# Loading the first expert blocks beside the end of layer 0, and other weights later

### What is the reference?

```python
xn = layernorm(x)
x = x + attn0(xn) + ffn0(xn)        # attn0: query projection, norms, a gated fast-weight MLP of 4 heads
xn = layernorm(x)
x = x + attn1(xn) + ffn1(xn)        # attn1: 16-head softmax attention; ffn1: ternary weights

def ffn0(u):                        # 16 routed experts, top 2, and 2 shared ones
    s = softmax(u @ centroids.T)
    topk_vals, topk_idx = top_k(s, 2)
    g = sum(one_hot(topk_idx, 16) * topk_vals[..., None], axis=-2)
    xe = einsum('bsd,eod->bseo', u, Wr) + br
    return u + einsum('bse,bseo->bso', g, xe) + (einsum('bsd,eod->bso', u, Ws) + sum(bs)) / 2

def ffn1(u):
    delta = 0.7 * mean(abs(w))
    return u @ (where(w > delta, 1, where(w < -delta, -1, 0)) * alpha).T + bias
```

### What was edited?

The tiles of layer 0 are reordered, so that weight slot 0 lies on `wq_b`, slot 1 on `w0_b` and `w2_b`, and the first four `xg` buffers on `xtok`. GpSimd issues the first four gathers and the first two weight loads ahead of the fence at the end of layer 0, once those tiles are read for the last time. SyncE loads the ternary weights after block 3, and the attention weights at every second block from 12 to 58 instead of every third from 0 to 69. The conversions follow: VectorE's sums of the ternary weights start 12 blocks later, as do the ternary values, and ScalarE scales the attention weights at blocks 24 to 70.

```diff
+        p("ws_b", [128, G, 1024], BF16)
+
+        p("skip0", [128, 10], F32)
+        p("skip1", [128, 2], F32)
         p("wq_b", [128, G, 1024], BF16)
         p("w0_b", [128, 4, 2, 512], BF16)
         p("w2_b", [128, 4, 2, 512], BF16)
         p("w1_b", [128, 4, 4, 256], BF16)
-        p("ws_b", [128, G, 1024], BF16)
         p("xt", [128, XR, 1024], F32)
+        p("sg", [128, 2, 1024], BF16)
         p("xtok", [128, 4, 1024], BF16)
...
-    e.wait_ge(K.wcast, 16 * NE)
...
+def pool_gather(K, e, i):
+    b = block_at(i)
+    if i >= 6:
+        e.wait_ge(K.p_tg, i - 5)
+    e.indirect_dma_start(out=K.xg[:, i % 6, :], out_offset=None, in_=K.xnd[:, :],
+                         in_offset=bass.IndirectOffsetOnAxis(ap=K.inv[:, b:b + 1], axis=0)).then_inc(K.xg_in[i % 6], 16)
+
+
+def pool_weights(K, e, i, last):
+    b = block_at(i)
+    wait(e, K.p_y, i - NS + 1)
+    e.indirect_dma_start(out=K.wsl[:, i % NS, :], out_offset=None, in_=K.wb[:, :],
+                         in_offset=bass.IndirectOffsetOnAxis(ap=K.widx[:, b:b + 1], axis=0),
+                         bounds_check=last, oob_is_err=False).then_inc(K.wl[i % NS], 16)
+
+
+def pool_first_blocks(K, e, last):
+
+    e.wait_ge(K.p_tn, NT)
+    for j in range(4):
+        e.wait_ge(K.xn_st[j], 16 * NT // 4)
+    e.wait_ge(K.i_in, 16)
     for i in range(4):
-        gather(i)
+        pool_gather(K, e, i)
+    e.wait_ge(K.wcast, 16 * NE)
+    e.wait_ge(K.v_rt, 1)
+    e.wait_ge(K.p_q, 4 * NCH)
+    pool_weights(K, e, 0, last)
+    e.wait_ge(K.p_h, 8 * NCH)
+    pool_weights(K, e, 1, last)
+
+
+def pool_blocks(K, e, last):
     for i in range(NB):
-        weights(i)
+        if i >= 2:
+            pool_weights(K, e, i, last)
         if i + 4 < NB:
-            gather(i + 4)
+            pool_gather(K, e, i + 4)
 
 
 def sp_blocks(K, e):
+
+    e.wait_ge(K.p_y, 4)
     for kg in range(G):
         e.dma_start(out=K.xn[:, kg, 0:2048].bitcast(F32), in_=K.wfT[kg * 128:(kg + 1) * 128, :]).then_inc(K.wf_in, 16)
     for i in range(NB):
-        if i % 3 == 0 and i < 72:
-            m = i // 3
+        if i % 2 == 0 and 12 <= i < 60:
+            m = (i - 12) // 2
+            e.wait_ge(K.p_y, i)
             wait(e, K.a_wg, m - 7)
             e.dma_start(out=K.xn[:, m % 8, 2048:4096].bitcast(F32),
                         in_=K.wqkv[m // 3 * 128:(m // 3 + 1) * 128, m % 3 * 1024:m % 3 * 1024 + 1024]).then_inc(K.wg_in[m % 8], 16)
...
                 m = e.matmul(out=K.pb[2 * (i % 2) + half][:], lhsT=K.xgT[:, i % 4, kg, :], rhs=K.wsl[:, i % NS, kg * 1024 + half * 512:kg * 1024 + half * 512 + 512],
                              start=(kg == 0), stop=(kg == G - 1))
         m.then_inc(K.p_y, 1)
-        if i == 20:
+        if i == 32:
             e.wait_ge(K.v_ab, 1)
             e.matmul(out=K.pb[6][:, 0:1], lhsT=K.onesf[:], rhs=K.wfabs[:, 8:9], start=True, stop=True).then_inc(K.p_ab, 1)
 
...
         e.wait_ge(K.p_y, i + 1)
         wait(e, K.y_st[i % 4], 16 * (i // 4))
         e.copy(out=K.yb[:, i % 4, :], in_=K.pbH[i % 2][:]).then_inc(K.a_y, 1)
-        if i % 3 == 2 and i < 74:
-            m = i // 3
+        if i % 2 == 0 and 24 <= i < 72:
+            m = (i - 24) // 2
             e.wait_ge(K.wg_in[m % 8], 16 * (m // 8 + 1))
             wait(e, K.wg_st[m % 2], 16 * (m // 2))
             e.activation(out=K.wg[:, m % 2, :], in_=K.xn[:, m % 8, 2048:4096].bitcast(F32), func=AF.Copy, bias=0.0, scale=K.gp[:, m // 3:m // 3 + 1]).then_inc(K.a_wg, 1)
...
         e.wait_ge(K.p_tg, i + 1)
         wait(e, K.p_y, i - 3)
         e.tensor_copy(out=K.xgT[:, i % 4].rearrange("p g t -> p (g t)"), in_=K.pb[4 + i % 2][:].bitcast(BF16)).then_inc(K.v_tg, 1)
-        if i == 4:
+        if i == 16:
             e.wait_ge(K.wf_in, 16 * G)
-        if 4 <= i < 12:
-            e.tensor_reduce(out=K.wfabs[:, i - 4:i - 3], in_=weight(i - 4), axis=AX.X, op=ALU.add, apply_absolute_value=True)
-        if i == 12:
+        if 16 <= i < 24:
+            e.tensor_reduce(out=K.wfabs[:, i - 16:i - 15], in_=weight(i - 16), axis=AX.X, op=ALU.add, apply_absolute_value=True)
+        if i == 24:
             e.drain()
             e.tensor_reduce(out=K.wfabs[:, 8:9], in_=K.wfabs[:, 0:8], axis=AX.X, op=ALU.add).then_inc(K.v_ab, 1)
-        if i == 24:
+        if i == 36:
             e.wait_ge(K.p_ab, 1)
             e.tensor_scalar(out=K.dcol[:, 0:1], in0=K.pb[6][:, 0:1], scalar1=0.7 / (1024.0 * 1024.0), scalar2=None, op0=ALU.mult)
             e.tensor_scalar(out=K.dcol[:, 1:2], in0=K.pb[6][:, 0:1], scalar1=-0.7 / (1024.0 * 1024.0), scalar2=None, op0=ALU.mult)
             e.drain()
-        if 24 <= i < 40 and i % 2 == 0:
-            kg = (i - 24) // 2
+        if 36 <= i < 52 and i % 2 == 0:
+            kg = (i - 36) // 2
             e.tensor_scalar(out=K.tern[:, kg, :], in0=weight(kg), scalar1=K.dcol[:, 0:1], scalar2=None, op0=ALU.is_gt)
             e.tensor_scalar(out=K.ttmp[:], in0=weight(kg), scalar1=K.dcol[:, 1:2], scalar2=None, op0=ALU.is_lt)
             e.drain()
...
 
 def pool_program(K, e):
     pool_setup(K, e)
+    last = e.to_reg(NE * 128 - 1)
+    pool_first_blocks(K, e, last)
     fence(K, e, 0)
-    pool_blocks(K, e)
+    pool_blocks(K, e, last)
     fence(K, e, 1)
     pool_combine(K, e)
     fence(K, e, 2)
```

More of the change, by code:

```diff
@@ L137, in alloc @@
         p("fh", [128, 4, 4], F32)
-        p("sg", [128, 2, 1024], BF16)
         p("gT", [20, T], BF16)
@@ L706, in dve_layer0 @@
         token(4 * NCH - 4 + t)
[L711 to L726, removed]
-    for i in range(4):
-        gather(i)
+def pool_gather(K, e, i):
[15 more added lines that the diff above has]
+    e.wait_ge(K.i_in, 16)
+    for i in range(4):
+        pool_gather(K, e, i)
[6 more added lines that the diff above has]
+def pool_blocks(K, e, last):
     for i in range(NB):
-        weights(i)
+        if i >= 2:
+            pool_weights(K, e, i, last)
         if i + 4 < NB:
-            gather(i + 4)
+            pool_gather(K, e, i + 4)
 def sp_blocks(K, e):
+    e.wait_ge(K.p_y, 4)
     for kg in range(G):
```

### What did one profiled run look like?

The page is one execution under the profiler, slowest core; times in us unless marked ns, Lnnn a source line. Parts: engine busy times, 40 slices in busy tenths (PEclk is TensorE's granted clock), DMA queues, the critical chain, the costliest instruction groups (busy, mean ns, idle before and its releaser), DMA issues.

```text
span 2631.4 us, 45201 instructions; the slowest of 8 cores (2601.4 to 2631.4 us)
## 1 busy us (share of the span) xinstructions
PE 2227.3 (85%) x14062; PEld 1145.0 (44%) x14306; DVE 1223.8 (47%) x2349; ACT 1537.8 (58%) x1587; POOL 528.8 (20%) x494
## 2 busy tenths in 40 slices
PE   0227999998658889847799999999999999999999
PEld 0223444444224445423364444444445555555457
DVE  3335333334212321169955565655555555554634
ACT  1454333333112223256539999999988888888972
POOL 2431111111114444243201111111111111111110
PEclk9999999999879999979999999999999999999999
DMA  9666787878597787688623211212123232222235
GB/s 190 228 216 73 128 136 137 144 136 138 181 306 255 232 276 214 200 259 284 233 77 77 53 41 46 55 37 58 45 50 82 55 77 63 78 62 63 71 106 195
DMA packets 165199, 352.40 MB, mean 134 GB/s; under 512 B 60759, under 2 KB 77143, under 8 KB 161134
## 3 DMA queue, kind: packets, MB, share of 16 engines
q1 hardware_dynamic: 113774, 197.30, 24.3%
q0 software_dynamic: 36224, 124.93, 23.9%
q10 hardware_dynamic: 14976, 27.27, 2.7%
HBM read 396.56 MB, written 123.81 MB: 198 GB/s over the span
## 4 chain that ended last, share of the span: by engine, by line
PE 70%; DMA 12%; DVE 6%; issue 4%; ACT 4%; DVEq 3%; SPq 1%; POOL 1%; ACTq 0%; POOLq 0%
PE pbH L1201 15%; PE pbH L1189 10%; PE pbH L1150 9%; PE pbH L765 7%; DMA wsl<-wb,widx 7%; PE pbH L1174 5%; PE pbH L1162 4%; PE pbH L576 4%; PE pbH L616 4%; DMA xt<-x 4%; PE pbH L605 4%; PE pbH L620 2%; ACT sexp L1254 2%; DVE x1r L916 1%; PE pbH L1154 1%
## 5 line engine op out<-in xcount | busy, mean ns | idle before, releaser
L1254 ACT ACTIVATE sexp<-pbH,ebs 128x1024 bf16<-128x1024 f32 x1024 | 1071.8, 1114 | 166.8 <-PE pbH L1189 138.4
L1201 PE MATMUL pbH<-sexp,va 128*128 128x512 bf16 x1899 | 497.6, 379 | 9.4 <-DVE raw L1325 1.1
L765 PE MATMUL pbH<-wsl,xgT 128*128 128x512 bf16 x1242 | 304.9, 397 | 67.5 <-DMA wsl<-wb,widx 62.2
L1189 PE MATMUL pbH<-qx,kx 64*128 64x512 bf16 x2048 | 316.0, 381 | 15.9 <-ACT sexp L1254 14.5
L778 ACT CAST yb<-pbH 128x1024 bf16<-128x1024 f32 x80 | 81.0, 1012 | 337.1 <-PE pbH L765 326.6
L1150 PE MATMUL pbH<-xn,wqk_b 128*128 128x256 bf16 x2048 | 268.6, 275 | 2.6 <-SPq L238 2.2
L1201 PEld LDWEIGHTS pbH<-sexp,va 128*128 128x128 bf16 x2048 | 193.8, 98 | 143.9 <-issue 12.2
L1330 DVE RECIPROCAL rec<-rec 128x128 f32<-128x128 f32 x256 | 241.1, 943 | 7.0 <-DMA rec<-raw 7.0
L1150 PEld LDWEIGHTS pbH<-xn,wqk_b 128*128 128x128 bf16 x2048 | 180.9, 98 | 119.0 <-issue 100.0
L765 PEld LDWEIGHTS pbH<-wsl,xgT 128*128 128x128 bf16 x1280 | 126.0, 101 | 214.4 <-issue 93.0
L801 DVE COPY xgT<-pbH 128x1024 bf16<-128x1024 bf16 x80 | 55.3, 691 | 326.1 <-PE pbH L752 310.9
(11 more groups left out here) (192 smaller groups left out, 2669.0 us busy)
## 6 DMA issues: line engine op xcount, KB each, us to landing
xt<-x SPq DMA_DIRECT2D x64, 512.0 KB, 6.5
wb<-Wr POOLq DMA_DIRECT2D x16, 2048.0 KB, 23.2
yd<-yb ACTq DMA_DIRECT2D x80, 256.0 KB
x1d<-xt SPq DMA_DIRECT2D x32, 512.0 KB, 17.7
x1p<-x1d SPq DMA_DIRECT2D x32, 512.0 KB
x1f<-x1r SPq DMA_DIRECT2D x32, 512.0 KB, 4.5
xr<-x1f SPq DMA_DIRECT2D x64, 256.0 KB
rec<-raw SPq DMA_DIRECT2D x128, 128.0 KB, 2.2
```

The source lines that it names most:

```text
L765: m = e.matmul(out=K.pb[2 * (i % 2) + half][:], lhsT=K.xgT[:, i % 4, kg, :], rhs=K.wsl[:, i % NS, kg * 1024 + half * 512:kg * 1024 + half ...
L1189: m = e.matmul(out=K.pb[2 * (t % 3) + half][:], lhsT=K.kx[rows, u % 2, lay, jb * 128:(jb + 1) * 128], rhs=K.qx[rows, u % 2, lay, c * TC:(c ...
L1201: m = e.matmul(out=K.pb[6][:], lhsT=K.va[:, (u // 2) % 2, jb, u % 2, 64 * h:64 * h + 128], rhs=K.sexp[:, t % 4, half * 512:half * 512 + 51 ...
L1254: e.activation(out=K.sexp[:, t % 4, :], in_=K.pbH[t % 3][:, 0:1024], func=AF.Exp, bias=K.ebs[:, u % 2, 4 * h + c:4 * h + c + 1]).then_inc( ...
```

### How long did it take before?

| what | us |
|---|---|
| timed runs | 2645.19, 2823.75, 2868.53 |
| median of the timed runs | 2823.75 |
| the profiled execution's own time | 2633.3 |
| its span (slowest core) | 2631.4 |
| spans of the 8 cores in it | 2601.4 to 2631.4 |
| PE, ACT, DVE busy | 2227.3, 1537.8, 1223.8 |
| matmuls of the expert blocks, busy | 304.9 |
| PE idle before them, most of it for `wsl` | 67.5 |

### What was predicted before the run?

The prediction took the start of the expert blocks to be bound by weight transfers, TensorE waiting on them. It took 30 + 8 - 12 = 26 us off 2645 us, giving 2619 us, range 2585 to 2648.

### What happened to the run time?

Run time went down by 0.72%.

| | before | after |
|---|---|---|
| median of 7 timed runs, us | 2642.98 | 2621.71 |
| lowest of them, us | 2629.45 | 2615.22 |
| ratio, 95% interval | | 0.9928, 0.99 to 0.9956 |
| profiled execution: slowest span, us | 2631.4 | 2613.4 |
| profiled execution: mean span of the 8 cores, us | 2621.2 | 2597.9 |

By the ratio the kernel became about 0.7% faster, 19 us of 2640. In some executions the cores of one die show a lower clock and the time is up to several per cent longer (the 2823.75 and 2868.53 us ahead of the prediction); the medians above count them, all ratios and mean spans here leave them out.

A forecast was written before the change was run, and what follows sets the result against it.

The forecast's parts named there:

- The start: First expert blocks: the other two weight loads, 4 MB, land near 720 us instead of 750, 30 us off the path.
- the second wait: After the first two expert blocks: the 23.78 us wait should lose about 8 us, having less traffic beside it.
- the load of 35.85 us: After layer 0's last store: the chain waits 35.85 us for expert weights up to 749.9, then runs two blocks.
- The idle time at layer 0's end: Before 700 us: the DMA share of 0.28 to 0.40 has room for four gathers and two weight loads, about 5 MB.
- 12 us given back in the middle: Later expert blocks: attention weights in 48 blocks instead of 72, plus ternary weights, add 1 us to some 12 weight waits.
- the late loads as a gain: Start of expert blocks: 4 MB of ternary weights and the first attention weights leave the queue behind the early loads.
- the sum of 26: Whole kernel: 30 us at the first loads plus 8 at the second wait minus 12 later, from 2645 to 2619 us.

### Why was the prediction right, and which of its terms were not what they seemed?

The time was forecast at 2619 us, a gain of 26; the kernel came to 2621.71, ratio 0.9928, a gain of 19. The main cause is that four token gathers and two of the four first expert weight loads, 5.24 MB, were moved into the DMA engines' idle time at the end of layer 0. With this part alone the kernel took 2616.01 us, ratio 0.9934, which is the whole gain; with the late ternary and attention weights alone it took 2631.95 us, ratio 0.9995. That the forecast time lies within 3 us of the measured one is in part luck: it starts from 2645 us, where the gain of 19 is one of 2640, and takes off 7 us too much.

**The start, 30 us because the third and fourth weight loads land near 720 us instead of 750, and 8 at the second wait: right as a sum.** On core 4 the third block started at 717.0 us instead of 750.2 and the fourth at 724.7 instead of 763.2. In the mean of the cores the fourth block was done 33.6 us earlier and the eighth 37.5, where the prediction had 38. But the two parts of the change make it together: the early loads alone are 24.5 us ahead at the eighth block, and putting 8 MB of other weights off behind the first transfers brings the other 13. The prediction did not separate them. (It also read the load of 35.85 us as a wait ahead of two blocks; it was the third block's load, and the first two ran within it, from 729.0 and 739.5 us. The sum does not hang on that.) It priced the weights alone: in the kernel before TensorE waited 14.1 us (mean of the cores) for gathered tokens ahead of the first block, and not at all after. The early gathers and the early weight loads were not tried one by one, so how they share the 21 us by which the first block comes earlier is not shown.

**The idle time at layer 0's end is free: right, by a narrow margin.** The DMA share there went from 0.28 to 0.92. On core 4 the median landing of the last loads of `x` went from 4.1 to 20.4 us, and in the chain of waits the last token's load appears with 17.65 us. Yet layer 0's last addition came at 696.3 us instead of 695.8, in the mean of the cores: the loads still arrived about when TensorE's last tokens did. With the late loads alone, so without the early ones, it came at 692.7, but 2.8 of these 3.6 us were there at the addition of eight tokens earlier (587.1 us against 589.9), ahead of the first early load; at most about 1 us is left as their price.

**12 us given back in the middle: the size right (14.0 us), the reason not.** The prediction had the same attention bytes in 48 blocks instead of 72, at 1 us for each of 12 weight waits. The waits are what grew: between blocks 29 and 69 TensorE waited 25.7 us for expert weights instead of 13.6, in the mean of the cores. But the loads had not lain in 72 blocks before; eight went out ahead of the first block and the last before block 49. The change moved them later: between blocks 29 and 69 there are now 14 of the 24 attention loads instead of 7, and 20 of their stores instead of 14, 5.2 MB more. With the loads cut to 8 columns in 1,024 that stretch took 170.7 us, with them at every third block 183.5 (13 loads and 13 stores in it), in the changed kernel 191.3 and before 177.3; over all seven kernels it rises by about 2.6 us per MB of these bytes.

**The step that was too kind: the late loads as a gain.** The prediction booked the ternary and attention weights' later place as help at the start and only part of it as repaid. Beside the early loads, what they win in the first 8 blocks (13 us) and what they lose between blocks 29 and 69 (14 us) cancel, and they added nothing to the time. By themselves they lower the mean over the cores by 6.0 us and leave the time of the slowest at a ratio of 0.9995. So the sum of 26 was too large, and closer to the 17 to 19 us that the early loads bring by themselves.

**Why the head start lasts.** Two explanations were tried. If the gain were simply 5.24 MB less to move behind the fence, at the 273 GB/s from 700 to 800 us in the kernel before, 19 us, then ten added loads of the same 5.24 MB in the middle would undo it. They took back 5.7 to 12.0 us, depending on how it is counted, and the kernel with them stayed at ratio 0.995. So, counted at the end of the blocks, an MB costs 1.1 to 2.3 us in the middle (2.2 for the attention loads), and 3.7 to 4.5 us at the start. That the start is dear because four blocks wait there for their first weights and TensorE has no block in hand fits the waits of core 4, but no run varied it. Moving bytes from the start out of the stage kept the higher price; of the 8 MB that were merely put off, a part came to lie in the middle and paid the price there.

### What carries over to other kernels?

When a stage opens with a wait for its first operands, load just these beside the end of the stage before, into tiles that are done with: that part alone was worth 17 to 19 us here, while putting the competing loads off added nothing to it. Before crediting a postponed load, find the stretch that will take its bytes and see whether the consumer already waits there; and read from the trace when a load is issued, not from the loop that it stands in (the 24 attention loads stood at every third of 72 blocks, and all were out before block 49). And look at a lead block by block, over all cores, rather than at the end only: 38 us gained and 14 lost is another finding than 24 gained.

### What did the runs show of the hardware that was not expected?

Loads on one queue are slowed by those on another. These are the issues from 640 to 700 us on core 4 (number, size of each, median us from issue to landing), first before:

```profile
xt<-x SPq DMA_DIRECT2D x4, 512.0 KB, 4.1
```

and after, with six indirect loads of GpSimd beside them:

```profile
xt<-x SPq DMA_DIRECT2D x4, 512.0 KB, 20.4
...
xg<-xnd,inv POOLq DMA_INDIRECT x4
...
wsl<-wb,widx POOLq DMA_INDIRECT x2
```

The `x` loads come from SyncE's queue and the expert weights from GpSimd's, and nothing was changed on the first. Core 4 shows it most: over the eight cores the medians are 4.1 to 14.6 us before and 10.1 to 24.9 after. By the Trainium skill, "DMA: Bandwidth & Descriptors", section on queues, rings and completion order, each DMA engine takes turns between the queues that have work for it, a packet at a time; the trace agrees in that a separate queue gave these loads no protection (4.1 to 20.4 us).

In the kernel before, the DMA engines of core 4 were busy throughout from 740 to 750 us (a DMA share of 1.00) and moved 347 GB/s. The Trainium skill, "HBM Reference", gives about 358 GB/s for a core whose neighbour on the same memory streams too; the trace's 347 GB/s lies just under it, but one core of an experiment had 370 GB/s over 20 us, so it is no ceiling here.

The slowest core can hide what the cores share. With the late loads alone the mean span fell by 6.0 us, while the time, which is that of the slowest core, had a ratio of 0.9995 (0.9979 to 1.001, so up to 5 us less is not excluded); with the early loads alone the mean span fell by 19.2 us and the time by 0.66%, 17 us.
